# Layer normalisations shared out again among four engines in an eight-core transformer block

## The edit

- Statistics: VectorE does `bn_stats` and one `bn_aggr` per tile. GpSimd forms the variance plus epsilon and the negated mean, then the power and the shift.
- Normalisations `x`, `xn`, `f`: GpSimd does the first two tiles of a half (`normp`), ScalarE the other two.
- The output projection is not copied out of PSUM by ScalarE. VectorE reads it there for the statistics and normalises all four tiles from there.
- The residual of the last stage (`resid`) is formed right after the statistics `y` are there, by ScalarE (four tiles) and GpSimd (bias), in `ya`. Before, VectorE formed it in `xn` after the transpose of the attention's output.
- The first clear of the query rows is now VectorE's first instruction, the key rows' stays on GpSimd, ahead of the second half's statistics.
- ScalarE does a small exponential at its start. The schedule's costs and weights (`PULL`, `SLACK`, `STAY`) are new, and with them the order on every engine.

Left out of this diff: the schedule's numbers and dependences, buffer declarations, and the added waits that go with them.

```diff
@@ -193,27 +196,27 @@
     "pv1": "P", "pv2": "P", "sum1": "P", "recip": "V", "scale": "V", "stats": "VG", "norm": "A",
-    "oproj": "PA", "x1": "V", "xnT": "PA", "proj2": "PAVS", "v2p": "PV", "max2": "PV", "top2": "PAS", "oev": "A",
-    "wts": "VA", "o2T": "PV", "aoT": "PA", "resid": "V", "fproj": "PV", "add": "V", "store": "S",
+    "oproj": "P", "normp": "G", "x1": "V", "xnT": "PA", "proj2": "PAVS", "v2p": "PV", "max2": "PV", "top2": "PAS", "oev": "A",
+    "wts": "VA", "o2T": "PV", "aoT": "PA", "resid": "AG", "fproj": "PV", "add": "V", "store": "S",
-    (("stats", "x", 0), "V"): 6.4, (("stats", "x", 1), "V"): 7.9, (("y0T", 0), "P"): 6.0, (("wsplit", 0), "A"): 7.4,
+    (("stats", "x", 0), "V"): 4.9, (("stats", "x", 1), "V"): 7.9, (("y0T", 0), "P"): 6.0, (("wsplit", 0), "A"): 7.4,
...
@@ -515,10 +527,11 @@
 ACT_FREES = ("V", "top1", "oproj", "xnT", "proj2", "top2", "aoT")
 DVE_FREES = ("y0T", "sum1", "rot", "max1", "v2p", "max2", "o2T", "fproj")
 PE_JOBS = ACT_FREES + DVE_FREES
-ACT_DOES = ACT_FREES + ("y0T", "wsplit", "split", "oev", "wts", "norm")
-DVE_DOES = tuple(k for k in DVE_FREES if k != "sum1") + ("wsplit", "stats", "split", "recip", "scale", "x1", "proj2", "wts", "resid", "add", "masks")
+ACT_DOES = tuple(k for k in ACT_FREES if k != "oproj") + ("y0T", "wsplit", "split", "oev", "wts", "norm", "resid")
+POOL_TILES = ("normp", "resid")
+DVE_DOES = tuple(k for k in DVE_FREES if k != "sum1") + ("wsplit", "stats", "split", "recip", "scale", "x1", "proj2", "wts", "add", "masks")
 DVE_FREE_RUNNING = ("recip", "max1", "max2", "rot", "split", "proj2", "top1")
-LINKS = {"stats": 3, "proj2": 1, "wts": 1, "resid": 1, "masks": 3}
+LINKS = {"stats": 1, "proj2": 1, "wts": 1, "masks": 3}
 def increments(item):
@@ -831,7 +848,7 @@
                     n = item[1]
                     sp.wait_ge(evac_done, after("evac_done", item))
-                    sp.wait_ge(blanked, 2)
+                    sp.wait_ge(q_blanked, 1)
                     for h in range(2):
                         sp.dma_start(qq[D1:D1 + 1, n % NQ, h, 1, :].bitcast(F32),
                                      mrow1[HT * h:HT * h + HT, n % 2, :].bitcast(F32)).then_inc(maxrow1[n], 16)
@@ -882,6 +899,8 @@
+                    elif old[0] == "oproj":
+                        pe.wait_ge(vec_done, after("vec_done", ("norm", "proj", old[1])))
@@ -1121,15 +1143,15 @@
                 if k == "wsplit":
                     wsplit(item)
                     return
-                if k == "norm":
-                    _, n, c = item
-                    src, dst = tiles_of(n)
-                    which = int(n != "y")
-                    act.wait_ge(pow_done, after("pow_done", ("stats", stats_for(n), c)))
+                if k in ("norm", "resid"):
+                    n, c = (item[1], item[2]) if k == "norm" else ("resid", item[1])
+                    src, dst = tiles_of(n, c)
+                    which = int(n != "resid")
+                    act.wait_ge(pow_done, after("pow_done", ("stats", "y" if k == "resid" else stats_for(n), c)))
                     if (n, c) == ("xn", 0):
                         act.wait_ge(ones1_placed[1], 16)
-                    for t in range(HT * c, HT * c + HT):
+                    for t in range(HT * c + (2 if k == "norm" else 0), HT * c + HT):
                         last = nc.scalar.activation(dst(t), src(t), ACT.Identity, scale=rstd[:, which, t:t + 1],
                                                     bias=shift[:, which, t:t + 1])
                     last.then_inc(evac_done, 1)
@@ -1177,16 +1199,16 @@
                     dst = y0t[:, half(item[1])]
                 if k == "V":
                     dst = v1[:, item[1], :]
-                if k == "oproj":
-                    dst = ya[:, tiles(item[1]), :].rearrange("p t e -> p (t e)")
                 if k == "aoT":
                     dst = xnt[:, half(item[1])]
                 nc.scalar.copy(dst, m[:, :]).then_inc(evac_done, 1)
+            act.wait_ge(const_done, 3)
+            nc.scalar.activation(spare[:], zero[:], ACT.Exp)
             for item in ORDER["A"]:
                 if item[0] in ("unit1", "unit2"):
                     unit(item)
-                elif item[0] in ACT_DOES:
+                elif "evac_done" in increments(item):
                     job(item)
@@ -1247,20 +1269,43 @@
             def power(item):
                 _, n, c = item
                 pool.wait_ge(vec_done, after("vec_done", item))
-                which = slice(int(n != "y"), 2)
-                add(rstd[:, which, tiles(c)], var[:, which, tiles(c)], neghalf[:, which, tiles(c)], ALU.pow)\
+                which, ts = slice(int(n != "y"), 2), tiles(c)
+                forms = [(0, 1.0, EPS), (1, 1.0 + EPS, EPS * EPS)] if n == "y" else [(1, 1.0, EPS)]
+                for k, times, plus in forms:
+                    nc.gpsimd.tensor_scalar(var[:, k, ts], moments[:, ts, 1], times, plus, ALU.mult, ALU.add)\
+                        .then_inc(pow_done, 1)
+                nc.gpsimd.tensor_scalar(lowmean[:, ts], moments[:, ts, 0], -1.0, 0.0, ALU.mult, ALU.add)\
                     .then_inc(pow_done, 1)
+                pool.wait_ge(pow_done, after("pow_done", item) - 2)
+                add(rstd[:, which, ts], var[:, which, ts], neghalf[:, which, ts], ALU.pow).then_inc(pow_done, 1)
                 pool.wait_ge(pow_done, after("pow_done", item) - 1)
-                m = mean[:, int(n != "y"):int(n != "y") + 1, tiles(c)]
-                add(shift[:, which, tiles(c)], rstd[:, which, tiles(c)],
-                    m if n != "y" else m.to_broadcast([P, 2, HT]), ALU.mult).then_inc(pow_done, 1)
+                m = lowmean[:, ts].unsqueeze(1)
+                add(shift[:, which, ts], rstd[:, which, ts], m.to_broadcast([P, 2, HT]) if n == "y" else m, ALU.mult)\
+                    .then_inc(pow_done, 1)
+
+            def normp(item):
+                _, n, c = item
+                src, dst = tiles_of(n, c)
+                pool.wait_ge(pow_done, after("pow_done", ("stats", stats_for(n), c)))
+                if (n, c) == ("xn", 0):
+
+                    pool.wait_ge(ones1_placed[1], 16)
+                for t in range(HT * c, HT * c + 2):
+                    nc.gpsimd.tensor_scalar(dst(t), src(t), rstd[:, 1, t:t + 1], shift[:, 1, t:t + 1], ALU.mult, ALU.add)\
+                        .then_inc(tiles_done, 1)
+
+            def resid(item):
+                c = item[1]
+                pool.wait_ge(evac_done, after("evac_done", item))
+                for t in (HT * c, HT * c + 2):
+                    w = width(t)
+                    y = ya[:, t:t + 2, 0:w]
+                    add(y, y, ob_bc[:, 0:w].unsqueeze(1).to_broadcast([P, 2, w]), ALU.add).then_inc(tiles_done, 1)
             def blank():
-                pool.wait_ge(pow_done, after("pow_done", ("stats", "x", 1)))
-                nc.gpsimd.memset(qq[D1:P, :, :, 1, :].bitcast(F32), 0.0).then_inc(blanked, 1)
+                pool.wait_ge(tiles_done, after("tiles_done", ("normp", "x", 0)))
+                nc.gpsimd.memset(k1[D1:P, :, :, 1, :].bitcast(F32), 0.0).then_inc(blanked, 1)
                 pool.wait_ge(blanked, 1)
-                nc.gpsimd.memset(k1[D1:P, :, :, 1, :].bitcast(F32), 0.0).then_inc(blanked, 1)
-                pool.wait_ge(blanked, 2)
             def consts():
@@ -1308,30 +1357,14 @@
                     dve.wait_ge(link, after("link", self.item) - increments(self.item)["link"] + self.n)
             def stats(ch, n, c):
-                ts = tiles(c)
-                for t in range(ts.start, ts.stop):
-                    last = V.bn_stats(st[:, t, :], tiles_of(n)[0](t))
+                ts = range(HT * c, HT * c + HT)
+                src = tiles_of(n, c)[0]
+                for t in ts:
+                    last = V.bn_stats(st[:, t, :], src(t))
                 last.then_inc(link, 1)
                 ch.wait()
-                V.tensor_tensor(sums[:, ts, :], st[:, ts, 1:3], st[:, ts, 4:6], ALU.add)
-                V.tensor_tensor(diff[:, ts], st[:, ts, 1], st[:, ts, 4], ALU.subtract).then_inc(link, 1)
-                ch.wait()
-                V.tensor_scalar(mean[:, int(n != "y"), ts], sums[:, ts, 0], -0.5, None, ALU.mult)
-
-                forms = [(0, 1.0, EPS), (1, 1.0 + EPS, EPS * EPS)] if n == "y" else [(1, 1.0, EPS)]
-                for k, times, plus in forms:
-                    V.tensor_scalar(vpart[:, k, ts], sums[:, ts, 1], times / E, plus, ALU.mult, ALU.add)
-                V.tensor_tensor(diff2[:, ts], diff[:, ts], diff[:, ts], ALU.mult).then_inc(link, 1)
-                ch.wait()
-                for k, times, _ in forms:
-                    last = V.scalar_tensor_tensor(out=var[:, k, ts], in0=diff2[:, ts], scalar=0.25 * times,
-                                                  in1=vpart[:, k, ts], op0=ALU.mult, op1=ALU.add)
-                return last
-
-            def normalise(c):
-                src, dst = tiles_of("y")
```

(127 more changed lines are left out.)

## The computation

```python
def layernorm(x): return (x - mean(x)) / sqrt(var(x) + 1e-5)          # over the 128 features
# attention: 8 heads of 64, rotary positions, causal, over 1024 tokens
q, k, v = rope(split(ln(x) @ Wq.T)), rope(split(ln(x) @ Wk.T)), split(ln(x) @ Wv.T)
out = merge(softmax(causal(q @ k.T / 8)) @ v) @ Wo.T
x = x + layernorm(out)
# second part: tokens in 4 blocks (experts) of 256; block e uses m = 128 >> e features
f_in = layernorm(x)
for e in range(4):
    xn = layernorm(f_in[block e]) * norm_w + norm_b
    q, k, v = (xn[:, :m] @ w[:, :m].T + b for w, b in (q_w,q_b),(k_w,k_b),(v_w,v_b))
attn = softmax(q @ k.T * 128**-0.5) @ v                                # 8 heads of 16, not causal
for e in range(4):
    outs[e] = pad(attn[block e][:, :m] @ o_w[:m, :m].T + o_b[:m]) + f_in[block e]
x = x + layernorm(concat(outs))
```

## Where the time went without the edit

| stretch, us | what | PE busy | DVE busy | ACT busy | POOL busy | granted clock |
|---|---|---|---|---|---|---|
| 0 to 12 | loads, first normalisation | 5.75 | 3.72 | 3.76 | 5.68 | 1.00 |
| 12 to 24 | splits of the weights, second half's normalisation | 3.88 | 7.15 | 5.10 | 7.57 | 0.94 |
| 24 to 50 | values, first heads | 23.91 | 18.27 | 9.29 | 11.24 | 0.90 |
| 112 to 135 | output projection of half 0 and what follows | 20.30 | 16.92 | 9.23 | 16.57 | 0.93 |
| 135 to 190 | attention of half 1 | 53.44 | 39.69 | 21.55 | 43.89 | 0.93 to 1.00 |
| 190 to 216 | output projection of half 1 and what follows | 18.67 | 21.25 | 8.63 | 10.29 | 0.87 |
| 216 to 310 | second attention | 92.85 | 74.36 | 62.33 | 0.00 | 1.00 |
| 310 to 339 | last projections, normalisations, stores | 15.73 | 12.68 | 13.88 | 2.44 | 0.78 |

### One profiled run, no edit

One profiled execution on the slowest core, in us unless ns is written; L12 is line 12 of the kernel. 1 busy time (PEld: TensorE's weight loads), 2 busy tenths in 40 slices (PEclk: granted clock), 3 DMA queues, 4 the chain that ended last, 5 costly groups with the idle time before them and its releaser, 6 DMA issues.

```text
span 339.1 us, 6634 instructions; the slowest of 8 cores (336.4 to 339.4 us)
## 1 busy us (share of the span) xinstructions
PE 295.6 (87%) x1612; PEld 190.2 (56%) x1612; DVE 244.8 (72%) x465; ACT 156.7 (46%) x312; POOL 139.1 (41%) x153
## 2 busy tenths in 40 slices
PE   3729989999999996989999947999999999999930
PEld 3728877867757865745657444554445545545430
DVE  1375878788789559879529986768889877785362
ACT  1534423432344163253345115756576667668631
POOL 6444449446759549499878913000000000000011
PEclk9787999999999998999999997899999999999985
DMA  5924876650340430062110220034200000000010
GB/s 129 275 49 113 210 188 146 144 135 6 94 97 0 95 93 0 3 162 54 38 46 19 64 55 11 0 87 98 70 2 1 4 1 1 3 1 3 0 32 31
DMA packets 15259, 21.68 MB, mean 64 GB/s; under 512 B 3244, under 2 KB 6764, under 8 KB 15224
## 3 DMA queue, kind: packets, MB, share of 16 engines
q1 hardware_dynamic: 15224, 21.27, 26.1%
HBM read 3.81 MB, written 0.52 MB: 13 GB/s over the span
## 4 chain that ended last, share of the span: by engine, by line
PE 62%; DVE 12%; DMA 6%; issue 6%; ACT 5%; POOL 3%; SPq 3%; DVEq 0%; ACTq 0%; POOLq 0%
PE ring L936 10%; PE attn L952 9%; PE ring L1039 9%; PE attn L926 7%; PE ring L989 5%; PE ring L906 4%; DMA ot<-wqk_dram 4%; PE ring L907 4%; PE ring L977 3%; DMA steps<-hilo 2%; PE ring L1021 2%; DVE ot L1401 2%; DVE mx L1451 2%; PE ring L910 2%; ACT probs L1098 2%
## 5 line engine op out<-in xcount | busy, mean ns | idle before, releaser
L1098 ACT ACTIVATE probs<-ring 128x512 f32<-128x512 f32 (+1 forms) x208 | 108.5, 589 | 74.4 <-PE ring L910 30.4
L1451 DVE TENSOR_REDUCE mx<-ring 128x1 fp32r<-128x512 f32 x128 | 79.5, 683 | 16.7 <-PE ring L1039 16.3
L1251 POOL TENSOR_TENSOR rstd<-var,neghalf 128x4 f32<-128x4 f32 (+1 forms) x8 | 9.4, 1170 | 142.2 <-DVE var L1327 142.2
L1220 POOL TENSOR_TENSOR probs<-probs 128x256 f32<-128x256 f32 (+2 forms) x64 | 57.8, 924 | 10.8 <-ACT probs L1098 4.6
L926 PE MATMUL attn<-probs,v 128*64 128x512 f32 (+3 forms) x192 | 35.5, 497 | 0.8 <-DVE ot L1406 0.6
L1233 POOL TENSOR_TENSOR rqk<-rtmp 128x256 f32<-128x256 f32 x32 | 24.9, 789 | 25.9 <-DVE rtmp L1364 23.0
L952 PE MATMUL attn<-probs,v 128*32 128x512 f32 x256 | 35.0, 618 | 0.6 <-ACT probs L1098 0.5
L1387 DVE TENSOR_REDUCE mx<-ring 128x1 f32<-128x512 f32 x64 | 32.8, 579 | 3.1 <-PE ring L989 3.1
L1401 DVE RECIPROCAL ot<-ring 128x256 f32<-128x256 f32 x16 | 27.3, 1733 | 9.3 <-PE ring L1004 9.3
L1364 DVE TENSOR_TENSOR rtmp<-ring,rope 128x512 f32<-128x512 f32 x32 | 21.4, 683 | 7.9 <-PE ring L977 6.5
L989 PE MATMUL ring<-k,steps 128*128 128x512 f32 (+2 forms) x64 | 23.2, 379 | 1.8 <-DMA steps<-hilo 1.5
(11 more groups left out here) (132 smaller groups left out, 543.8 us busy)
## 6 DMA issues: line engine op xcount, KB each, us to landing
steps<-hilo SPq DMA_DIRECT2D x24, 256.0 KB, 3.9
steps<-hilo SPq DMA_DIRECT2D x24, 128.0 KB, 3.6
k<-hilo SPq DMA_DIRECT2D x8, 256.0 KB, 3.4
steps<-hilo SPq DMA_DIRECT2D x32, 64.0 KB, 2.0
rope<-rope_in_dram SPq DMA_DIRECT2D x2, 512.0 KB, 9.7
k<-hilo SPq DMA_DIRECT2D x8, 128.0 KB, 3.7
k<-hilo SPq DMA_DIRECT2D x16, 64.0 KB, 2.0
qs<-hilo SPq DMA_DIRECT2D x16, 64.0 KB, 2.0
```

Source lines behind the costliest of these rows:

```text
L1098: nc.scalar.activation(probs[:, SLOT_OF[u], c0:c1], bank_of(item)[:, c0:c1], ACT.Exp, scale=SCALE1 if item[0] == "unit1" else SCALE2).then ...
L1220: add(a[:, q0:], a[:, q0:], probs[:, SLOT_OF[u], c0:c0 + HALF - q0], ALU.add).then_inc(sum_done, 1)
L1451: last = V.tensor_reduce(mx2[:, a, b, HT * h + qb:HT * h + qb + 1], m[:, :], AX_X, ALU.max)
```

## Forecast, written ahead of the run

The time was taken as PE's busy time, 295 us, plus the stretches in which PE starves. Savings of 2.5, 0.7, 1.5 and 0.8 us sum to 5.5: 342.2 - 5.5 = 336.7, rounded to 336.9, range 333.0 to 341.0 us.

## Timing with the edit

The edit saved 0.51% of the run time.

The kernel after the change takes 340.65 us (339.47 to 342.11), the one before 342.51 us in the same comparison: a ratio of 0.9949, with an interval of 0.9926 to 0.9972. That is 1.9 us faster, where 5.5 us were forecast.

A forecast was written before the change was run, and what follows sets the result against it.

The forecast's parts named there:

- three starved stretches: Start, stretch after the second output projection, and tail: PE starves there and the change touches the work; 2.5, 1.5, 0.8 us off.
- The way to the other side that was named: PE's dense stretches: rotations and sums queued on GpSimd behind normalisation tiles open gaps of some 10 us; time 346 us.
- The start: Before PE's steady work: table load hidden, half of each normalisation off ScalarE, earlier weight casts, fewer GpSimd clears; 2.5 us off.
- the early exponential: At ScalarE's start: it hides the table load, of which 0.96 us lies on the chain.
- The first output projection: Chain beside attention: the ScalarE copy and some queueing behind exponentials go; 0.7 us off.
- The second output projection: Exposed chain, 202.19 to 214.16 us: VectorE normalises from PSUM in about 1.2 us, not 1.66; xn halves; 1.5 us off.
- The tail: Between the statistics at 330.80 us and the last sum: only the normalisation shortens, 1.65 to about 0.85 us; 0.8 us off.

## Review

### Why the prediction was wrong

The forecast was 336.9 us, 5.5 us less than before, and gave 0.68 to a gain of over 1%. The measured time is 340.65 us, a gain of 0.5% (ratio 0.9949, 0.9926 to 0.9972). It lies near the upper end of the stated range of 333.0 to 341.0 us, and two misses offset each other in part to bring it there: a collision of about 7 us that had no term in the sum, and a gain of 8.8 us without it, where 5.5 were summed. (The terms add up to 336.7 us; the 336.9 is 0.2 us beside the sum.)

- **The main cause: the new order sets two GpSimd clears beside VectorE work that they shut out.** With one wait added, so that GpSimd's two clears of 128x4096 (3.5 us each) start only after VectorE has formed the high and low parts of the second attention's first projections, the kernel took 333.39 us, ratio 0.9743 (0.9699 to 0.9787). The change is thus worth 8.8 us, and the collision takes about 7 of them back (7.3 by the times, 7.1 by the ratios). In the kernel after the change one VectorE operation on 128x512 took 0.68, 4.13 or 7.58 us by core beside those clears and 0.48 elsewhere, and TensorE then waited 2.7, 6.1 or 7.1 us, in a stretch in which the kernel before had it nearly always busy. With the clears moved the operation took 0.68 us on every core and TensorE waited 0.2 us. The time is that of the slowest core, and in the profiled execution five of eight lost 6 us or more.

- **The step that failed** is the one that priced three starved stretches and the first output projection, and called the rest dense. It held that beyond these a lighter VectorE or ScalarE gains little, and had no term for what the new order puts beside what. The way to the other side that was named, gaps in dense stretches, did open, but not by its mechanism: it blamed rotations and sums queued behind normalisation tiles on GpSimd and gave 346 us; it was VectorE that waited, for clears that the kernel before has too, at another moment. The trace of the kernel before could have warned: its first such clears lay beside reciprocals that read PSUM and were not held, but its second pair lay beside a cast that took 1.63 us in place of 0.42, and the diff showed that the order on every engine would change.

- **The start, 2.5 us forecast.** TensorE's idle time in the first 24 us fell from 14.4 to 11.5 us on core 0 (24 less 9.63 and 12.55 us busy), and the wait for the split value weights from 6.2 to 3.6 us. That is about the size forecast. The part put on the early exponential, 0.96 us, came to 0.5 us when it was taken away (333.93 against 333.39 us), inside the intervals.

- **The first output projection, 0.7 us forecast.** TensorE's idle time from 112 to 135 us fell from 2.7 to 1.0 us on core 0 (23 less 20.30 and 21.96 us busy). What of it is the copy that ScalarE no longer makes was not tried apart.

- **The second output projection, 1.5 us forecast.** From the statistics to the end of `xn` the chain went from 11.97 to 11.39 us, 0.6 us. The shortening was there but smaller than priced: the second power still takes 1.65 us, and the small GpSimd operations that stand where VectorE's were start 0.27 to 0.34 us apart. Yet TensorE's idle time from 190 to 216 us fell by 4.2 us (7.33 to 3.18): in the new order it did 132 matmuls there in place of 91. Of that, 1.6 us come back between 216 and 310 us (1.15 to 2.72). Ahead of this chain, the cast that the kernel before had beside its second clears is no longer held; the trace suggests up to 1.2 us for that.

- **The tail, 0.8 us forecast, gave 0.22** (5.92 to 5.70 us from the statistics to the last sum). GpSimd's two tiles take 0.89 us, and VectorE's sum starts 0.44 us after their end (333.88 + 0.89 to 335.21 us), where it had started 0.09 us after ScalarE's four tiles. Halving the work did not halve the hop.

- **Together the shorter hops carry little of the gain.** With the normalisations whole and the statistics on VectorE again, but in the new order and with the clears out of the way, the kernel took 333.94 us, only 0.5 us over 333.39, which the intervals do not tell from nothing. The gain does stand in the places that were priced, but the old ways of working have it there too (TensorE's idle time on core 0, us):

| stretch, us | kernel before | after the change, clears moved | the same with the old normalisations and statistics |
|---|---|---|---|
| 0 to 24 | 14.4 | 11.0 | 11.5 |
| 112 to 135 | 2.7 | 1.0 | 0.9 |
| 190 to 216 | 7.3 | 3.1 | 3.4 |
| 216 to 310 | 1.1 | 3.7 | 3.1 |
| 310 to the end | 13.7 | 13.0 | 13.4 |

The 5.5 us were summed from hops; the 8.8 us came mostly with the order, the PSUM reading, the early residual and the moved first clear, which were not separated. Undoing the normalisations alone gave 335.85 us, so the parts do not add up: putting the statistics back on VectorE won 1.9 us there (1.4 by the ratios, at the edge of the intervals), and why is open.

By the Trainium skill, SBUF — State Buffer, section "Who interferes with whom", an instruction of VectorE with two inputs contends with a GpSimd instruction that reads SBUF, not with one that only writes it. The trace agrees: with two SBUF inputs, the low part of the keys took 0.69 us beside a clear (142.54 us on core 1) as it did elsewhere. The same section has the loser blocked for the whole instruction of the one that issued first. The durations agree with a hold for whole instructions (0.68 us, and 3.45 or 6.90 us more), but not with the first to start as the winner: a VectorE operation shown as starting 0.33 us ahead of the clear lost to it on five of eight cores, and on two of them to the next clear too. On core 5 GpSimd's last row sum still ran when the operation is shown as starting (to 141.64 us, against 141.25). So VectorE may have been waiting already when the clear followed the row sum; the traces do not show at which moment each engine asks.

### What to carry to other kernels

When a change brings a new order, look for long GpSimd memsets, and for what VectorE does beside them in the new place: one-input copies, casts and scalings between SBUF tensors can be held for all of it, and reads of PSUM, maxima and reciprocals were not. Here a semaphore that lets the memset start after such work gave about 7 us, with its own cost counted; cutting the memset in pieces did not help. And if a kernel's cores spread by some 7 us in one execution, compare the duration of the same instruction across cores before pricing anything.

### What the runs showed of the hardware

- VectorE and GpSimd fell into step ahead of the collision: in all eight cores the first clear started 0.33 to 0.34 us after VectorE's operation, and still the winner differed from core to core.
- Sixteen back-to-back memsets of 128x512 let a waiting VectorE operation in at once (0.68 us), after a few (2.06 us) or only at the end (8.15 us).
- A wait of TensorE costs beyond itself. TensorE did nothing from 144.50 to 151.58 us; the granted clock was 1.00 up to 148 us, 0.50 from there to 154 us and 1.00 again from 155 us. Matmuls that take 0.23 us at the full clock (155.54 below) took 0.43 us, the lower level of the two, for some 3 us (chain of waits of the kernel after, slowest core):

```profile
153.43 0.43 PE ring L926
153.85 0.43 PE ring L927
154.28 0.43 PE ring L926
154.71 0.36 PE ring L927
155.07 0.24 PE ring L926
155.30 0.23 PE ring L927
155.54 0.23 PE ring L926
```
